# Ranking routed tokens with one VectorE prefix sum over masks laid out by expert

## What was changed

Masks and running counts are laid out by expert, then by tile, with one column ahead of each expert's tiles that holds the first rank of its region. After a group's mask is written, VectorE runs one scan over all 4 x 17 = 68 columns; a second operand, 0 in each expert's first column and 1 elsewhere, starts the sum anew for each expert. GpSimd's 16 additions go. Two casts go from each routing, since the operations behind them read the integers directly, and one cast goes from each steering. GpSimd sets three further constants. The rank matmuls read strided views.

```diff
-        which = sb("which", [P, TPC, NE])
+        which = sb("which", [P, NE, TPC])
-        mask = sb("mask", [P, NT, NE])
-        before = sb("before", [P, NT + 1, NE])
+        mask = sb("mask", [P, NE, NT + 1])
+        before, carry = sb("before", [P, NE, NT + 1]), sb("carry", [P, NE, NT + 1])
...
+            pool.memset(mask[:, :, 1:NT + 1], 0.0).then_inc(s["consts"], 1)
+            pool.memset(carry[:, :, 0:1], 0.0).then_inc(s["consts"], 1)
+            pool.memset(carry[:, :, 1:NT + 1], 1.0).then_inc(s["consts"], 1)
...
-            def running_counts(g):
-
-                pool.wait_ge(s["mask_r"], g + 1)
-                for t in range(TPC * g, TPC * g + TPC):
-                    wait(pool, "cum_r", t)
-                    pool.tensor_tensor(before[:, t + 1, :], before[:, t, :], mask[:, t, :], ALU.add).then_inc(s["cum_r"], 1)
...
             residual(2)
-            running_counts(0)
             coefficients(3, 0)
...
             residual(3)
-            running_counts(1)
             scatter_rows(1)
             coefficients(5, 1)
-            running_counts(2)
             scatter_rows(2)
             coefficients(6, 1)
-            running_counts(NG - 1)
...
             def ranks(g):
-                pe.wait_ge(s["mask_r"], g + 1)
-                pe.wait_ge(s["cum_r"], TPC * (g + 1))
+                pe.wait_ge(s["cum_r"], g + 1)
                 at = TPC * g
-                pe.matmul(bank[5][:, 8:24], low_tri[:, :], mask[:, TPC * g:TPC * g + TPC, :].rearrange("p t e -> p (t e)"),
-                          start=True, stop=False)
-                last = pe.matmul(bank[5][:, 8:24], ones_f[:, :], before[:, at:at + TPC, :].rearrange("p t e -> p (t e)"),
-                                 start=False, stop=True)
+                dst = bank[5][:, 8:24].rearrange("p (e t) -> p e t", e=NE)
+                pe.matmul(dst, low_tri[:, :], mask[:, :, at + 1:at + 1 + TPC], start=True, stop=False)
+                last = pe.matmul(dst, ones_f[:, :], before[:, :, at:at + TPC], start=False, stop=True)
...
                 ch.then(dve.tensor_copy(ki[:, :], key[:, :]))
-                ch.then(dve.tensor_copy(kf[:, :], ki[:, :]))
-                ch.then(dve.tensor_tensor(flag[:, :], kf[:, :], key[:, :], ALU.is_gt))
-                ch.then(dve.tensor_tensor(ki[:, :], kf[:, :], flag[:, :], ALU.subtract))
+                ch.then(dve.tensor_tensor(flag[:, :], ki[:, :], key[:, :], ALU.is_gt))
+                ch.then(dve.tensor_tensor(ki[:, :], ki[:, :], flag[:, :], ALU.subtract))
                 ch.then(dve.tensor_scalar(ki[:, :], ki[:, :], NE - 1, None, ALU.bitwise_and))
-                ch.then(dve.tensor_copy(kf[:, :], ki[:, :]))
-                dve.tensor_tensor(mask[:, TPC * g:TPC * g + TPC, :], kf[:, :].unsqueeze(2).to_broadcast([P, TPC, NE]),
+                dve.tensor_tensor(mask[:, :, TPC * g + 1:TPC * g + TPC + 1], ki[:, :].unsqueeze(1).to_broadcast([P, NE, TPC]),
                                   which[:, :, :], ALU.is_equal).then_inc(s["mask_r"], 1)
+                dve.wait_ge(s["mask_r"], g + 1)
+                dve.tensor_tensor_scan(before[:, :, :].rearrange("p e t -> p (e t)"), carry[:, :, :].rearrange("p e t -> p (e t)"),
+                                       mask[:, :, :].rearrange("p e t -> p (e t)"), 0.0, ALU.mult,
+                                       ALU.add).then_inc(s["cum_r"], 1)
...
                 ch.then(dve.tensor_scalar(used[:, :], used[:, :], 0x7F80, None, ALU.bitwise_and))
-                ch.then(dve.tensor_copy(have[:, :], used[:, :]))
```

More of the change, by code:

```diff
@@ L201, in build @@
         low_tri, ones_f = sb("low_tri", [P, P]), sb("ones_f", [P, P])
-        which = sb("which", [P, TPC, NE])
-        key, key0, kf, ki, flag = sb("key", [P, TPC]), sb("key0", [P, TPC]), sb("kf", [P, TPC]), sb("ki", [P, TPC], I32), sb("flag", [P, TPC])
-        mask = sb("mask", [P, NT, NE])
-        before = sb("before", [P, NT + 1, NE])
+        which = sb("which", [P, NE, TPC])
+        key, key0, ki, flag = sb("key", [P, TPC]), sb("key0", [P, TPC]), sb("ki", [P, TPC], I32), sb("flag", [P, TPC])
+        mask = sb("mask", [P, NE, NT + 1])
+        before, carry = sb("before", [P, NE, NT + 1]), sb("carry", [P, NE, NT + 1])
         ranked, place = sb("ranked", [P, TPC, NE]), sb("place", [P, NT], U32)
@@ L209, in build @@
         used = sb("used", [1, NE], I32)
-        have, left, taken = sb("have", [1, NE]), sb("left", [1, NE]), sb("taken", [1, NE])
+        left, taken = sb("left", [1, NE]), sb("taken", [1, NE])
         cut, fresh = sb("cut", [1, len(PHASES) - 1, NE + 1]), sb("fresh", [1, NE])
@@ L526, in _ @@
             for e in range(NE):
-                pool.memset(which[:, :, e:e + 1], float(e)).then_inc(s["consts"], 1)
-                pool.memset(before[:, 0, e:e + 1], float(REGION * e // P)).then_inc(s["consts"], 1)
+                pool.memset(which[:, e:e + 1, :], float(e)).then_inc(s["consts"], 1)
+                pool.memset(mask[:, e, 0:1], float(REGION * e // P)).then_inc(s["consts"], 1)
             pool.iota(pay[:, :, 2 * P:ROW].bitcast(I32), pattern=[[P, NT], [0, ROW - 2 * P]], base=0,
@@ L889, in ranks @@
             def ranks(g):
-                pe.wait_ge(s["mask_r"], g + 1)
-                pe.wait_ge(s["cum_r"], TPC * (g + 1))
+                pe.wait_ge(s["cum_r"], g + 1)
                 at = TPC * g
-                pe.matmul(bank[5][:, 8:24], low_tri[:, :], mask[:, TPC * g:TPC * g + TPC, :].rearrange("p t e -> p (t e)"),
-                          start=True, stop=False)
-                last = pe.matmul(bank[5][:, 8:24], ones_f[:, :], before[:, at:at + TPC, :].rearrange("p t e -> p (t e)"),
-                                 start=False, stop=True)
+                dst = bank[5][:, 8:24].rearrange("p (e t) -> p e t", e=NE)
+                pe.matmul(dst, low_tri[:, :], mask[:, :, at + 1:at + 1 + TPC], start=True, stop=False)
+                last = pe.matmul(dst, ones_f[:, :], before[:, :, at:at + TPC], start=False, stop=True)
                 if g in [last_group for last_group, _ in PHASES]:
-                    last = pe.matmul(bank[5][:, 32:32 + NE], ones_f[:, :], before[:, at + TPC, :], start=True, stop=True)
+                    last = pe.matmul(bank[5][:, 32:32 + NE], ones_f[:, :], before[:, :, at + TPC], start=True, stop=True)
                 last.then_inc(s["rank_p"], 1)
@@ L1476, in places @@
                         ch.then(dve.tensor_tensor(used[:, :], bank[5][0:1, 32:32 + NE], room[0:1, b, :], ALU.add))
[L1477 to L1480, removed]
+                ch.then(dve.tensor_tensor(ranked[:, :, :], bank[5][:, 8:24].rearrange("p (e t) -> p t e", e=NE),
+                                          mask[:, :, TPC * g + 1:TPC * g + TPC + 1].rearrange("p e t -> p t e"), ALU.mult))
+                ch.then(dve.tensor_reduce(key[:, :], ranked[:, :, :], AX.X, ALU.add))
+                dve.tensor_copy(place[:, TPC * g:TPC * g + TPC], key[:, :]).then_inc(s["place_r"], 1)
             def steering(ch, b):
@@ L1485, in steering @@
                 ch.then(dve.tensor_scalar(used[:, :], used[:, :], 0x7F80, None, ALU.bitwise_and))
-                ch.then(dve.tensor_copy(have[:, :], used[:, :]))
                 if b:
-                    dve.scalar_tensor_tensor(out=jump[:, :], in0=taken[:, 1:NE], scalar=float(REGION), in1=have[:, 0:NE - 1],
+                    dve.scalar_tensor_tensor(out=jump[:, :], in0=taken[:, 1:NE], scalar=float(REGION), in1=used[:, 0:NE - 1],
                                              op0=ALU.add, op1=ALU.subtract)
-                    ch.then(dve.tensor_tensor(left[:, :], have[:, :], taken[:, :], ALU.subtract))
+                    ch.then(dve.tensor_tensor(left[:, :], used[:, :], taken[:, :], ALU.subtract))
                 else:
-                    dve.tensor_scalar(jump[:, :], have[:, 0:NE - 1], -1.0, float(REGION), ALU.mult, ALU.add)
-                    ch.then(dve.tensor_copy(left[:, :], have[:, :]))
+                    dve.tensor_scalar(jump[:, :], used[:, 0:NE - 1], -1.0, float(REGION), ALU.mult, ALU.add)
+                    ch.then(dve.tensor_copy(left[:, :], used[:, :]))
                 for e in range(1, NE - 1):
@@ L1537, in _ @@
             ch.then(dve.tensor_tensor(rw_bc[:, P + 1:P + 2], rw_bc[:, P + 1:P + 2], rb_bc[:, :], ALU.add))
-            dve.wait_ge(s["consts"], 2 + 2 * NE + 3 + len(PHASES) + 2 * (len(PHASES) - 1))
+            dve.wait_ge(s["consts"], 2 + 2 * NE + 6 + len(PHASES) + 2 * (len(PHASES) - 1))
             def steered(b):
```

## The program it belongs to

```python
x = _layer_norm(src + attn, ln1_g, ln1_b)
keys = (x @ router_w + router_b)[..., 0]
expert_idx = jnp.remainder(jnp.floor(keys).astype(jnp.int32), N_EXPERTS)      # N_EXPERTS = 4
ff_out = jnp.zeros_like(x)
for e in range(N_EXPERTS):
    h = jax.nn.relu(x @ W1[e] + b1[e])
    y = h @ W2[e] + b2[e]
    ff_out = ff_out + jnp.where((expert_idx == e)[..., None], y, 0.0)
return _layer_norm(x + ff_out, ln2_g, ln2_b)
```

## Baseline

| what | value |
|---|---|
| median of 3 executions | 330.18 us (329.62 to 332.05) |
| the profiled execution | 329.64 us, span of the trace 327.9 us |
| VectorE (DVE) busy | 245.9 us, 75% |
| TensorE (PE) busy | 250.7 us, 76% |
| GpSimd (POOL) busy | 169.4 us, 52% |
| chain that ended last, by engine | PE 33%, DVE 30%, POOL 15%, issue 11% |
| GpSimd's running counts (L586) | 16 additions, 199 ns each, first at 204.5 us, last at 270.9 us |
| GpSimd idle before them, until the mask (L1468) | 9.9 us in 4 times |

### Its profile

The page is one execution under the profiler, slowest core; times in us unless marked ns, Lnnn a source line. Parts: engine busy times, 40 slices in busy tenths (PEclk is TensorE's granted clock), DMA queues, the critical chain, the costliest instruction groups (busy, mean ns, idle before and its releaser), DMA issues.

```text
span 327.9 us, 7311 instructions
## 1 busy us (share of the span) xinstructions
PE 250.7 (76%) x2319; PEld 170.5 (52%) x2319; DVE 245.9 (75%) x677; ACT 187.5 (57%) x408; POOL 169.4 (52%) x362
## 2 busy tenths in 40 slices
PE   1577658777687766687899998899899959589860
PEld 1243425545455445453465555556455849489750
DVE  4997879988888887487447497859897777728881
ACT  3225598896997966555655764656546323325410
POOL 2315566665765655612294156858233545735674
PEclk9999699997997979579999999999999996959995
DMA  4799940000000000000000000010024343536600
GB/s 140 209 337 336 336 135 2 1 0 2 0 0 4 1 0 2 0 0 0 2 2 4 2 2 1 22 47 2 2 99 132 120 125 100 158 109 188 183 23 21
DMA packets 22011, 23.37 MB, mean 71 GB/s; under 512 B 1841, under 2 KB 18638, under 8 KB 21974
## 3 DMA queue, kind: packets, MB, share of 16 engines
q1 hardware_dynamic: 20598, 19.72, 20.9%
q0 software_dynamic: 1376, 3.18, 2.7%
HBM read 10.80 MB, written 12.29 MB: 70 GB/s over the span
## 4 chain that ended last, share of the span: by engine, by line
PE 33%; DVE 30%; POOL 15%; issue 11%; SPq 3%; DMA 3%; ACT 2%; POOLq 1%; DVEq 1%; ACTq 0%
PE scores L826 6%; POOL ln_tmp L488 6%; PE bank L875 6%; DVE pair_st L1306 5%; DVE early L1300 4%; DVE mneg L1424 3%; PE bank L683 3%; PE scores L976 3%; PE bank L991 2%; PE scores L842 2%; DVE sums L1432 2%; DVE early L360 2%; PE scores L709 2%; PE bank L779 1%; DMA x_rows<-sorted_rows 1%
## 5 line engine op out<-in xcount | busy, mean ns | idle before, releaser
L1424 DVE TENSOR_REDUCE mneg<-scores 128x8 bf16<-128x1024 f32 x32 | 39.0, 1221 | 26.1 <-PE scores L826 26.0
L1160 ACT ACTIVATE probs<-scores 128x1024 f32<-128x1024 f32 x32 | 33.0, 1030 | 31.3 <-PE scores L846 31.1
L1300 DVE TENSOR_TENSOR_SCAN early<-a_both,bank 128x512 f32<-128x512 f32 x32 | 38.8, 1213 | 4.8 <-issue 4.6
L463 POOL TENSOR_SCALAR a_both<-early 128x508 f32<-128x508 f32 x32 | 19.7, 614 | 34.4 <-ACT early L1056 30.5
L683 PE MATMUL bank<-ident,early 128*128 128x128 f32 x136 | 25.2, 317 | 7.5 <-DVE early L360 3.0
L722 PE MATMUL scores<-ident,early 128*128 128x128 f32 x64 | 16.8, 328 | 17.3 <-DVE early L1318 16.4
L488 POOL TENSOR_TENSOR ln_tmp<-ln_tmp,minus_half 128x8 f32<-128x8 f32 x16 | 26.4, 1648 | 1.3
L1056 ACT ACTIVATE early<-scores,gate_wT 128x512 f32<-128x512 f32 x28 | 20.0, 713 | 10.3 <-issue 3.7
L976 PE MATMUL scores<-h_bwd,w_of 128*128 128x128 f32 x152 | 23.5, 304 | 2.0 <-issue 1.3
L722 PEld LDWEIGHTS scores<-ident,early 128*128 128x128 f32 x64 | 10.5, 171 | 27.8 <-issue 27.8
L1066 ACT ACTIVATE early<-bank,pair_co 128x128 f32<-128x128 f32 x64 | 24.4, 488 | 0.7 <-POOLq L496 0.7
(11 more groups left out here) (240 smaller groups left out, 716.8 us busy)
## 6 DMA issues: line engine op xcount, KB each, us to landing
sorted_rows<-blank SPq DMA_DIRECT2D x1, 8710.0 KB, 31.4
w_of<-in_L_ffn_W_dram SPq DMA_DIRECT2D x19, 256.0 KB, 2.8
late<-sorted_rows SPq DMA_DIRECT2D x15, 130.0 KB, 2.4
x_rows<-in_x_dram SPq DMA_DIRECT2D x4, 256.0 KB, 3.2
w_s<-in_L_ffn_W_dram SPq DMA_DIRECT2D x4, 256.0 KB, 4.1
x_rows<-sorted_rows SPq DMA_DIRECT2D x4, 130.0 KB, 3.2
ctx_rows<-in_ctx_dram SPq DMA_DIRECT2D x1, 256.0 KB, 3.2
ctx_rows<-in_L_ffn_b_dram SPq DMA_DIRECT2D x1, 256.0 KB, 31.2
```

Of the source, the lines that this page charges most:

```text
L463: pool.tensor_scalar(a_buf[d][:, (k // 2) % 2, :, keep], tiles(keep_buf[:, i, :])[:, :, keep], CLAMP_HI, CLAMP_LO, ALU.min, ALU.max).then_ ...
L1160: act.activation(probs[:, n % 2, :, :].rearrange("p (i h j) q -> p h i j q", i=2, j=4)[:, h], exp_banks, ACT.Exp, scale=SCALE).then_inc(s[ ...
L1300: dve.tensor_tensor_scan(out_s, a, b, 0.0, ALU.mult, ALU.add).then_inc(s["s_ready"], 1)
L1424: dve.tensor_reduce(mneg[:, n % 2, h::2, 0:4], high_banks if max_at(n, h) else low_banks, AX.X, ALU.max, negate=True).then_inc(s["mx_r"], 1)
```

## On the chip

New time over old: 0.9936, so faster.

The changed kernel took 328.08 us (median of 16 executions, 326.03 to 329.73) against 330.7 us before (16 executions in the same sessions). The ratio, taken within sessions, is 0.9936, interval 0.9911 to 0.9962: 2.1 us faster, between 1.3 and 2.9; the two medians lie 2.6 us apart. The forecast was 328.6 us. Executions of one kernel lie 3 to 5 us apart, so the times settle no difference under about 1 us. Such differences are read from traces, and a trace is one execution.

A forecast was written before the change was run, and what follows sets the result against it. Bound by VectorE's net time in the attention loop and by waits through the last group's ranking among the first expert slots. About 1.2 us there plus 0.4 earlier gives 1.6: 330.2 to 328.6 us, range 326.6 to 330.4.

The forecast's parts named there:

- several terms of the sum: Whole kernel: about 1.2 us from the last group's ranking onward plus about 0.4 from earlier groups, 1.6 us in all.
- the second steering: Steering in the attention loop: its dropped cast lies in slack and gives nothing on the chain.
- the third steering: Steering behind the wait after the last group's ranking: loses one cast, worth 0.2 us.
- The step that failed: Last group's ranking: removing four GpSimd additions lets TensorE rank 1.2 us sooner; the wait removed is worth about 0.95 us.
- VectorE's wait of 0.95 us: At 276.73, for an expert matmul queued behind the last group's ranks: goes with TensorE 1.2 us sooner, worth about 0.95.
- netted the casts against the scan: Each routing on VectorE: two casts dropped, about 0.2 us each, against a scan of 0.3, saving 0.1.
- the first steering: The one steering counted on the busy stretch of the attention loop: its dropped cast saves 0.2 us.
- no gain from the ranks: Earlier groups: only VectorE's net savings count; GpSimd freed there shortens nothing on the chain.
- The rival: GpSimd, not pausing for masks, meets VectorE's small operations: six meetings cost 5 us, giving 333.6; chance of over 1% slower 0.05.

## Review

### Why the total was right and the cause was not where the forecast put it

**The total.** The forecast of 328.6 us, 1.6 us faster, held: 328.08 us were measured, and by the ratio of 0.9936 the gain is 2.1 us (1.3 to 2.9). That it came so close is in part luck, as several terms of the sum missed and made up for each other.

**The main cause is the dropped casts on VectorE, not the scan that replaced GpSimd's additions.** With the casts alone dropped and every addition left on GpSimd, the time was 0.9921 of before (0.9879 to 0.9962). With the scan in place and the casts put back it was 0.9992 (0.9959 to 1.0026), 0.3 us faster with an interval from 1.4 us faster to 0.9 us slower; the two intervals overlap only from 0.9959 to 0.9962. All five kernels without the casts were timed at 0.9912 to 0.9936, whoever made the counts; the two changed kernels that kept the casts, the one with the scan and one with unused matmuls in TensorE's wait, were at 0.9992 and 0.9998. A dependent cast of four elements costs VectorE 0.20 us from start to start. Two fewer shorten a busy routing by 0.42 us with the additions on GpSimd (3.39 to 2.97 us from the group's first subtraction to the next maximum in the first routing), and 0.41 us in the second. In the trace of that kernel, the part that holds the whole change, from VectorE's subtraction for the last group's front rows to its relu behind the last steering, is 2.76 us shorter: 0.83 us from these two routings, 0.49 us at the second steering, 1.27 us between the start of the last routing and the addition of the fourth slot (0.41 of it in the routing, most of the rest a wait), and 0.19 us at the third steering.

**The step that failed: what the additions' removal is worth.** The forecast said that TensorE would rank the last group 1.2 us sooner, that VectorE's wait of 0.95 us behind it would go, and that this would give most of the gain. The first half is as the trace has it: from the first operation of the last routing to the first rank matmul it is 3.23 us before and 1.95 us after, 1.28 us less, and the wait is gone. In this pair of traces that is also the largest piece: of the 2.03 us that the part with the change is shorter, 1.27 us lie between the start of the last routing and the fourth slot's addition. But the wait does not carry the measured time. It went or nearly went in three kernels that each did one thing alone: with the casts dropped, where TensorE still waited 2.02 us for the additions, about 0.2 us of it was left; with the scan in place and the casts put back, and with eight unused matmuls in TensorE's wait, it was gone, and these two were timed at 0.9992 and 0.9998. With the additions put back in the last group alone, the trace lost 0.85 us from the last routing on, but the time stayed at 0.9936 (0.9902 to 0.9969). Each of these intervals leaves room for some of the forecast's 1.2 us; none shows it.

The forecast had netted the casts against the scan on VectorE. There it was right: a busy routing is 0.04 and 0.07 us shorter after the change, where 0.1 was forecast. The scan (0.30 us) eats nearly all that two casts (0.4) give.

**Smaller terms.** The forecast gave the first steering 0.2 us on the chain. VectorE does it 0.44 us faster, and then waits 0.49 us for TensorE; nothing is kept. VectorE's timeline of the changed kernel, the end of the first steering and the next maximum:

```profile
241.39 0.15 DVE L1507 TENSOR_TENSOR taken<-cut 1x4 f32<-1x4 f32 x1
242.03 1.23 DVE L1414 TENSOR_REDUCE mneg<-scores 128x8 bf16<-128x1024 f32 x1 [0.49 <-PE scores L818]
```

The forecast put the second steering in slack. It was on the chain: from the reciprocal ahead of it to the relu of the second slot it is 4.82 us before and 4.28 after. The dropped cast is not all of that: the three kernels with the cast took 4.54 to 4.82 us, four of the five without it 4.28 to 4.35, and the fifth 4.62, with one small operation of 0.41 us that took 0.15 elsewhere. The forecast gave the third steering 0.2 us. From the fourth slot's addition to the relu behind it, it is 4.09 us after and 3.93 before, because a wait ahead of that relu is 0.83 us and was 0.47; with the casts alone dropped it is 3.74. Why the wait is longer in some traces stays open.

In the first group the forecast saw no gain from the ranks. TensorE's wait there fell from 2.06 to 0.82 us, and the way from the first routing to the second from 25.69 to 25.35 us; with the casts put back it was 25.76, so the scan gives back there about what it costs VectorE. Behind the second routing nothing comes back.

**The rival.** The forecast's way to a slower kernel was that GpSimd, freed of the masks, would meet VectorE's small operations more often. It did not: the multiplication that took 1.00 us before takes 1.00 us after, and those of the other three routings take 0.14 to 0.16. One meeting went: a cast of the first group that took 0.50 us beside a GpSimd addition takes 0.17, as GpSimd is done sooner. With GpSimd's additions made for nobody in their old places, the part of the trace that holds the change took 77.67 us against 77.69, and the ratio was 0.9932.

**What stays open.** Whether the scan gives anything beside the casts. In the traces it shortens the part from the last routing on by 0.82 us where the casts are in, and by 0.85 us beside the kernel with only the last group's additions put back; beside the kernel with the casts alone dropped it shortens nothing. The difference goes with TensorE's granted clock behind its wait: in the kernel before, TensorE idled 2.42 us and then worked 5.4 us at 0.50 of full speed (1.2 GHz); in the changed kernel it idled 1.15 us, and the same work took 4.8 us at 0.64 on average. With eight unused matmuls in that wait the clock stayed at 1.00 (2.4 GHz), the same work took 3.3 us, and VectorE's wait was gone with casts and additions as before. With the casts alone dropped the idle time was 2.02 us and the work took 4.5 us at 0.62; in the kernel with the last group's additions put back it was 1.96 us, and the work took 5.4 us at 0.50. With the scan and the casts put back 1.56 us of idling were followed by 5.4 us at 0.50. So the length of the low stretch is not fixed by the wait alone, and what else fixes it no run here shows. The times resolved neither the 0.85 us lost with the additions put back nor the 1.05 us won with the wait filled, both from the last routing on.

The Trainium skill's page "TensorE: Matmul & The Clock Gate" (section "What's actually happening") says that "the default state is throttled, and activity releases the throttle"; the traces of the kernel before and of the one with the filled wait agree, with 0.50 behind 2.42 us of idling and 1.00 where the idle time was filled.

### What to carry to other kernels

Count the dependent small operations on the engine that the loop waits for: each tiny cast cost 0.20 us here, and dropping eleven of them bought what a rewritten prefix sum did not: with the casts alone dropped the ratio was 0.9921, with the scan alone 0.9992. When work moves from a slack engine to the busy one, price what it adds there (0.30 us a scan) against the wait that it removes, and test each part of a change alone: two parts that net to the right total can hide which one earns it. A wait of the tensor engine may cost more behind it than in it: in the changed kernel's trace 1.15 us of waiting stood ahead of 4.8 us of work that took 3.3 us where the wait was filled. Look at the granted clock of the stretch after the wait, and time the kernel before counting on the gain: with the wait filled the measured time stayed at 0.9998 (0.9962 to 1.0033) of before.

### What the runs showed of the hardware

- A plain copy of four floats on VectorE took 0.40 us, where the cast of four integers that replaced it took 0.15 us. The copy ended (240.87 + 0.40 = 241.27) with GpSimd's scatter instruction that had begun before it (240.34 + 0.96 = 241.30). In the kernel with the casts put back it was 243.88 and 243.91, with the filled wait 240.74 and 240.77. The cast, in the kernel with the casts alone dropped, ran through such an instruction (240.38 to 241.34) in 0.15 us, and likewise in the four other kernels without the casts. VectorE's and GpSimd's timelines of the kernel before, then VectorE's with the casts alone dropped:

```profile
240.87 0.40 DVE L1493 COPY left<-have 1x4 f32<-1x4 f32 x1
240.34 0.96 POOL L594 DMA_INDIRECT sorted_rows<-pay,place  x1 [0.30 <-issue]
```

```profile
240.71 0.15 DVE L1490 CAST left<-used 1x4 f32<-1x4 int32 x1
```

- Another cast did wait. In the kernel before, the first group's cast of 128x4 floats to unsigned integers took 0.50 us and ended (209.71) with a GpSimd addition (208.42 + 1.26 = 209.68). In the changed kernel that addition began at 204.94, and the cast, at 208.68, took 0.17 us. VectorE's and GpSimd's timelines of the kernel before:

```profile
209.21 0.50 DVE L1480 CAST place<-kf 128x4 uint32<-128x4 f32 x1
208.42 1.26 POOL L578 TENSOR_TENSOR pay<-x,b2ln_bc 128x512 f32<-128x512 f32 x1 [0.18 <-POOL norm_co L564]
```

- The multiplication of two four-element tiles that took 1.00 us (228.13 to 229.13) ended with a GpSimd addition (227.83 to 229.11); after the change 228.32 and 228.31:

```profile
227.83 1.28 POOL L572 TENSOR_TENSOR xnb<-bo_bc,xn 128x512 f32<-128x512 f32 x1
```

```profile
227.03 1.28 POOL L575 TENSOR_TENSOR xnb<-bo_bc,xn 128x512 f32<-128x512 f32 x1
```

The Trainium skill's page "SBUF — State Buffer" (section "Who interferes with whom") says that VectorE and GpSimd hold a shared port pair exclusively, that a VectorE operation with two SBUF inputs contends with a GpSimd operation that reads SBUF, that a copy may contend as well, and that the one that starts first keeps the other waiting to its end; the rows above agree, with 1.00 against 0.16 us for the multiplication and 0.40 us for the copy, where the cast in its place took 0.15.

- The scan takes 299 ns for 68 columns and 1,213 ns for 512: (1,213 - 299) / 444 = 2.06 ns a column and about 0.16 us besides. A second scan right behind the first took 274 ns.
